# A routed two-expert layer: operands of the ranks and slots in PSUM, rows of eight tiles interleaved in DRAM

## What was changed

Ranks and slots: for k = 1 the mask takes the expert numbers from PSUM and the scan a zero from PSUM (it adds it, where before it took the mask twice with a maximum); for both k the bases of the slots and the sums of rank and base lie in PSUM. Slots become row numbers by shifts and masks, since the rows of eight tiles are now interleaved in DRAM: row p of tile t of a unit of eight lies at p * 8 + t. So a unit of rows loads in packets of 2 KB, and a pair of tiles stores in packets of 512 B. The row numbers come in three parts (1, 3 and 5 of the 9 groups of 7 columns) where they came in nine. A unit of rows is 4 pairs where it was 3; the last unit has a pad pair, which is filled with zeros in `expert_out`.

```diff
-UNIT = 3
+UNIT = 4
+UNITS = -(-PAIRS // UNIT)
+UROWS = 2 * UNIT * P
+CUTS = (0, 1, 4, NG)
...
             def load_rows(h, u):
-                n = h * (PAIRS // UNIT) + u
+                n = h * UNITS + u
                 if n >= RING:
-                    sp.wait_ge(s_rT, UNIT * (n - RING + 1))
-                sp.dma_start(rows_in[:, n % RING], sorted_rows[h][u * (2 * UNIT * P):(u + 1) * (2 * UNIT * P), :].rearrange(
-                    "(t p) r -> p t r", t=2 * UNIT)).then_inc(s_rows[n % RING], 16)
+                    g, v = (n - RING) // UNITS, (n - RING) % UNITS
+                    sp.wait_ge(s_rT, g * PAIRS + min(UNIT * (v + 1), PAIRS))
+                sp.dma_start(rows_in[:, n % RING].rearrange("p q n -> p (q n)"),
+                             sorted_rows[h][u * UROWS:(u + 1) * UROWS, :].rearrange("(p t) r -> p (t r)", t=2 * UNIT)
+                             ).then_inc(s_rows[n % RING], 16)
...
-                while n >= WRING and u <= (n - WRING + 2) // UNIT + 1 and u < 2 * units:
+                ahead = min(n - WRING + 2 + UNIT, 2 * PAIRS - 1)
+                while n >= WRING and u <= unit_of(ahead):
...
                     if l % GL == 0:
                         if k == 0:
                             pool.wait_ge(s_ln2, l // GL + 1)
-                        pool.wait_ge(s_slot, NG * k + l // GL + 1)
+                    if l % GL == 0 and l // GL in CUTS:
+                        pool.wait_ge(s_slot, (len(CUTS) - 1) * k + 1 + CUTS.index(l // GL))
...
-                act.dma_start(expert_out[h][q * (2 * P):(q + 1) * (2 * P), :].rearrange("(t p) d -> p t d", t=2),
+                rows = expert_out[h].rearrange("(u p t) d -> u p t d", p=P, t=2 * UNIT)
+                act.dma_start(rows[q // UNIT, :, 2 * (q % UNIT):2 * (q % UNIT) + 2, :],
                               y_e[:, n % YRING]).then_inc(s_st[n % YRING], 16)
...
-                ch.link(dve.tensor_tensor(m, iota_e[:, :].unsqueeze(2).broadcast_to([P, E, CL]),
+                flat = m.rearrange("p e l -> p (e l)")
+                iota, other = (iota_e[:, :], flat) if k == 0 else (iota_p, zero_p.broadcast_to([P, E * CL]))
+                ch.link(dve.tensor_tensor(m, iota.unsqueeze(2).broadcast_to([P, E, CL]),
                                           top[:, 2 + k:3 + k, span].broadcast_to([P, E, CL]), ALU.is_equal))
-                flat = m.rearrange("p e l -> p (e l)")
-                ch.link(dve.tensor_tensor_scan(rank[k][:, c].rearrange("p e l -> p (e l)"), flat, flat, 0.0,
-                                               ALU.add, ALU.max))
+                ch.link(dve.tensor_tensor_scan(rank[k][:, c].rearrange("p e l -> p (e l)"), flat, other, 0.0,
+                                               ALU.add, ALU.max if k == 0 else ALU.add))
...
+            iota_p, zero_p = ps[:, 6, 0:E], ps[:, 6, E:E + 1]
+            base_p = ps[:, 3, 0:CHUNKS * E].rearrange("p (c e) -> p c e", e=E)
+
+            def rows_of(k, a, z):
+                i = row_i[:, :, a:z]
+                ch.link(dve.tensor_copy(i[:, 0], top[:, 6, a:z]))
+                dve.tensor_scalar(i[:, 1], i[:, 0], 7, 2 * UNIT - 1, ALU.logical_shift_right, ALU.bitwise_and
+                                  ).then_inc(s_dve, 1)
+                dve.tensor_scalar(i[:, 2], i[:, 0], P - 1, 3, ALU.bitwise_and, ALU.logical_shift_left
+                                  ).then_inc(s_dve, 1)
+                dve.tensor_scalar(i[:, 3], i[:, 0], 10, 10, ALU.logical_shift_right, ALU.logical_shift_left
+                                  ).then_inc(s_dve, 1)
+                ch.at = ch.at + 3
+                dve.wait_ge(s_dve, ch.at)
+                ch.link(dve.tensor_tensor(i[:, 1], i[:, 1], i[:, 2], ALU.bitwise_or))
+                dve.tensor_tensor(slot_i[:, k, a:z], i[:, 1], i[:, 3], ALU.bitwise_or).then_inc(s_slot, 1)
...
-                ch.link(dve.scalar_tensor_tensor(out=base, in0=base, scalar=-1.0,
+                ch.link(dve.scalar_tensor_tensor(out=base_p, in0=base, scalar=-1.0,
...
-                    r, m = rank[k][:, c, :, a:a + GL], mask[k][:, c, :, a:a + GL]
+                    m = mask[k][:, c, :, a:a + GL]
                     span = slice(GL * g, GL * (g + 1))
-                    ch.link(dve.tensor_tensor(r, r, base[:, c].unsqueeze(2).broadcast_to([P, E, GL]), ALU.add))
-                    ch.link(dve.tensor_tensor(m, m, r, ALU.mult))
+                    r = ps[:, 4 + g % 2, 0:E * GL].rearrange("p (e l) -> p e l", l=GL)
+                    ch.link(dve.tensor_tensor(r, base_p[:, c].unsqueeze(2).broadcast_to([P, E, GL]),
+                                              rank[k][:, c, :, a:a + GL], ALU.add))
+                    ch.link(dve.tensor_tensor(m, r, m, ALU.mult))
                     ch.link(dve.tensor_reduce(top[:, 6, span], m.rearrange("p e l -> p l e"), AX_X, ALU.add))
-                    dve.tensor_copy(slot_i[:, k, span], top[:, 6, span]).then_inc(s_slot, 1)
+                    if g + 1 in CUTS[1:]:
+                        rows_of(k, GL * CUTS[CUTS.index(g + 1) - 1], GL * (g + 1))
...
             for c in range(CHUNKS):
                 choose(c)
+            ch.link(dve.tensor_copy(iota_p, iota_e[:, :]))
+            ch.link(dve.memset(zero_p, 0.0))
             place(0)
```

More of the change, by code:

```diff
@@ L56, in dve_upto, with unit_of @@
     return sum(j in DVE_HC for j in range(k + 1)) - sum(j + N in DVE_HC for j in range(k + 1, 0))
+def unit_of(n):
+    return (n // PAIRS) * UNITS + (n % PAIRS) // UNIT
 def pool_upto(k):
@@ L76, in build @@
           Wr, br, W1, b1, W2, b2, out):
-    sorted_rows = [nc.dram_tensor(f"sorted_rows{k}", (TILES * P, C), F32, kind="Internal").ap() for k in range(2)]
-    expert_out = [nc.dram_tensor(f"expert_out{k}", (TILES * P, C), F32, kind="Internal").ap() for k in range(2)]
+    sorted_rows = [nc.dram_tensor(f"sorted_rows{k}", (UNITS * UROWS, C), F32, kind="Internal").ap() for k in range(2)]
+    expert_out = [nc.dram_tensor(f"expert_out{k}", (UNITS * UROWS, C), F32, kind="Internal").ap() for k in range(2)]
     packed = nc.dram_tensor("packed", (E, P, WROW), F32, kind="Internal").ap()
@@ L126, in build @@
         gate2 = sb("gate2", [P, L])
+        row_i = sb("row_i", [P, 4, L], I32)
         slot_i = sb("slot_i", [P, 2, L], I32)
@@ L290, in _ @@
                 sp.dma_start(sorted_rows[k].rearrange("(p j t) r -> p j (t r)", p=P, t=2 * UNIT),
-                             pad_rows[:, :].unsqueeze(1).broadcast_to([P, TILES // (2 * UNIT), 2 * UNIT * C])
+                             pad_rows[:, :].unsqueeze(1).broadcast_to([P, UNITS, 2 * UNIT * C])
+                             ).then_inc(s_padw, 16)
+            for k in range(2):
+                sp.dma_start(expert_out[k].rearrange("(u p t) d -> u p t d", p=P, t=2 * UNIT)[UNITS - 1, :, TILES % (2 * UNIT):, :],
+                             pad_rows[:, 0:(2 * UNIT - TILES % (2 * UNIT)) * C].rearrange("p (t d) -> p t d", d=C)
                              ).then_inc(s_padw, 16)
@@ L313, in load_rows @@
             def load_rows(h, u):
-                n = h * (PAIRS // UNIT) + u
+                n = h * UNITS + u
                 if n >= RING:
-                    sp.wait_ge(s_rT, UNIT * (n - RING + 1))
-                sp.dma_start(rows_in[:, n % RING], sorted_rows[h][u * (2 * UNIT * P):(u + 1) * (2 * UNIT * P), :].rearrange(
-                    "(t p) r -> p t r", t=2 * UNIT)).then_inc(s_rows[n % RING], 16)
+                    g, v = (n - RING) // UNITS, (n - RING) % UNITS
[3 more added lines that the diff above has]
+                             ).then_inc(s_rows[n % RING], 16)
             sp.wait_ge(s_pack, 16 * 5)
             sp.wait_ge(s_xT, NG)
-            units = PAIRS // UNIT
             u = 0
@@ L326, in _ @@
                 h, q = n // PAIRS, n % PAIRS
-                while n >= WRING and u <= (n - WRING + 2) // UNIT + 1 and u < 2 * units:
-                    if u % units == 0:
-                        sp.wait_ge(s_disp[u // units], 16 * L)
-                    load_rows(u // units, u % units)
+                ahead = min(n - WRING + 2 + UNIT, 2 * PAIRS - 1)
+                while n >= WRING and u <= unit_of(ahead):
+                    if u % UNITS == 0:
+                        sp.wait_ge(s_disp[u // UNITS], 16 * L)
+                    load_rows(u // UNITS, u % UNITS)
                     u = u + 1
@@ L414, in _ @@
             chunk(NDC - 1, True)
-            pool.wait_ge(s_padw, 32)
+            pool.wait_ge(s_padw, 64)
             for k in range(2):
@@ L568, in rows_T @@
             def rows_T(n):
-                u = n // UNIT
+                u = unit_of(n)
                 pe.wait_ge(s_rows[u % RING], 16 * (u // RING + 1))
@@ L573, in rows_T @@
                     pe.wait_ge(s_rTc, n - 1)
-                pe.transpose(ps[:, n % 2, 0:P], rows_in[:, u % RING, n % UNIT, :], ident[:, :]).then_inc(s_rT, 1)
+                pe.transpose(ps[:, n % 2, 0:P], rows_in[:, u % RING, n % PAIRS % UNIT, :], ident[:, :]).then_inc(s_rT, 1)
             def hidden(n):
```

(4 more changed lines are left out.)

## The program it belongs to

```python
h = tok(x)                       # strided convolution, normalisation, leaky ReLU -> (128, 63, 64)
h = h + attn(layernorm(h))       # a selective scan over 63 steps, 16 states
xf = layernorm(h).reshape(-1, 64)
logits = xf @ Wr + br                                        # 64 experts
topk_logits, topk_idx = jax.lax.top_k(logits, 2)
gates = jax.nn.softmax(topk_logits, axis=1)
for e in range(64):
    y = jax.nn.relu(xf @ W1[e] + b1[e]) @ W2[e] + b2[e]      # 64 -> 128 -> 64
    out = out + combine[:, e:e + 1] * y                      # combine holds the two gates
return h + out
```

## Baseline

| | |
|---|---|
| time, median of 3 runs | 1132.23 us (1130.65 to 1132.6) |
| the profiled execution | 1130.22 us, span 1128.0 us |
| busy, TensorE matmul / VectorE / ScalarE / GpSimd | 560.8 / 615.3 / 318.7 / 553.5 us |
| granted TensorE clock, mean | 0.611 |
| DMA packets, all / under 512 B | 154222 / 102018 |
| scatters L424, 126 | 130.4 us busy |
| gathers L432, 126 | 122.3 us busy |

### One profiled run, no edit

One profiled execution on the slowest core, in us unless ns is written; L12 is line 12 of the kernel. 1 busy time (PEld: TensorE's weight loads), 2 busy tenths in 40 slices (PEclk: granted clock), 3 DMA queues, 4 the chain that ended last, 5 costly groups with the idle time before them and its releaser, 6 DMA issues.

```text
span 1128.0 us, 9114 instructions
## 1 busy us (share of the span) xinstructions
PE 560.8 (50%) x2036; PEld 362.2 (32%) x2036; DVE 615.3 (55%) x1000; ACT 318.7 (28%) x525; POOL 553.5 (49%) x395
## 2 busy tenths in 40 slices
PE   5637036565565565658000210399992009996000
PEld 4637011121121121158000110277771007775000
DVE  1496599989989989859997000133330003335211
ACT  2213824544444444276000000133330003332000
POOL 0012158978898888700487777300017740001775
PEclk9956557888787778855555555555555555555555
DMA  7999980000000000000020121288883218783211
GB/s 267 243 108 74 52 4 1 1 0 0 0 0 0 0 0 0 0 0 1 12 85 26 48 60 53 70 203 198 202 202 68 45 34 201 195 202 95 49 50 43
DMA packets 154222, 81.56 MB, mean 72 GB/s; under 512 B 102018, under 2 KB 148994, under 8 KB 154178
## 3 DMA queue, kind: packets, MB, share of 16 engines
q1 hardware_dynamic: 110514, 64.32, 31.6%
q10 hardware_dynamic: 35600, 8.47, 3.4%
q0 software_dynamic: 8064, 8.27, 3.1%
HBM read 58.31 MB, written 31.13 MB: 79 GB/s over the span
## 4 chain that ended last, share of the span: by engine, by line
PE 28%; POOL 27%; issue 19%; DVE 15%; another core or an unknown queue 4%; ACT 3%; SPq 1%; DMA 1%; POOLq 0%; DVEq 0%; ACTq 0%
PE ps L595 11%; POOL hh_ring L404 9%; PE ps L584 8%; POOL w_ring L383 7%; POOL sorted_rows L424 6%; POOL xt L432 5%; DVE hh_ring L946 3%; PE ps L574 2%; PE ps L456 2%; PE ps L506 2%; PE ps L523 1%; DVE mi L1013 1%; DVE xt L908 1%; DVE w_ring L1001 1%
## 5 line engine op out<-in xcount | busy, mean ns | idle before, releaser
L523 PE MATMUL ps<-hh_ring,ident 128*128 128x512 f32 x272 | 187.4, 827 | 169.1 <-POOL hh_ring L404 101.8
L432 POOL DMA_INDIRECT xt<-expert_out,slot_i x126 | 122.3, 971 | 278.6 <-DMA expert_out<-x_w 240.8
L424 POOL DMA_INDIRECT sorted_rows<-xp,slot_i x126 | 130.4, 1035 | 109.7 <-DVE slot_i L1055 72.5
L383 POOL TENSOR_TENSOR w_ring<-xt,bc 128x1024 f32<-128x1024 f32 x64 | 153.0, 2396 | 35.7 <-issue 35.7
L595 PE MATMUL ps<-x_w 128*128 128x64 f32 x504 | 139.8, 433 | 60.0 <-issue 57.7
L523 PEld LDWEIGHTS ps<-hh_ring,ident 128*128 128x128 f32 x272 | 59.3, 240 | 296.6 <-POOL hh_ring L404 164.9
L404 POOL TENSOR_TENSOR hh_ring<-hh_ring,bc 128x1024 f32<-128x1024 f32 x56 | 131.8, 2354 | 41.9 <-DVE hh_ring L946 41.9
L1082 DVE TENSOR_SCALAR x_w<-ps,x_w 128x128 f32<-128x128 f32 x126 | 44.2, 351 | 193.1 <-PE ps L584 102.1
L946 DVE TENSOR_TENSOR_SCAN hh_ring<-ps,w_ring 128x1024 f32<-128x1024 f32 x64 | 145.7, 2277 | 0.1
L595 PEld LDWEIGHTS ps<-x_w 128*128 128x128 f32 x504 | 116.6, 321 | 88.4 <-issue 85.5
L584 PE MATMUL ps<-x_w 64*128 64x128 f32 x504 | 100.8, 498 | 80.9 <-issue 80.9
(11 more groups left out here) (153 smaller groups left out, 606.3 us busy)
## 6 DMA issues: line engine op xcount, KB each, us to landing
x_w<-packed SPq DMA_DIRECT2D x252, 128.5 KB
sorted_rows<-pad_rows SPq DMA_DIRECT2D x2, 4032.0 KB, 19.2
x_w<-sorted_rows SPq DMA_DIRECT2D x42, 192.0 KB
expert_out<-x_w ACTq DMA_DIRECT2D x126, 64.0 KB
packed<-in_L_ffn_W SPq DMA_DIRECT2D x3, 2048.0 KB, 47.2
x_w<-in_x SPq DMA_DIRECT2D x7, 448.0 KB, 9.8
packed<-in_L_ffn_b SPq DMA_DIRECT2D x1, 2048.0 KB, 77.4
sorted_rows<-xp,slot_i POOLq DMA_INDIRECT x126
```

The costliest lines, as they stand in the source:

```text
L383: pool.tensor_tensor(w_ring[:, k % 4, :].rearrange("p (d s) -> p d s", s=S), up3[:, bass.ds(c * DC, DC), :], bc[:, k:k + 1, :].broadcast_t ...
L424: pool.indirect_dma_start(out=sorted_rows[k], out_offset=bass.IndirectOffsetOnAxis(ap=slot_i[:, k, l:l + 1], axis=0), in_=xp1[:, l, 0:C], ...
L432: pool.indirect_dma_start(out=y[:, l, :], out_offset=None, in_=expert_out[k], in_offset=bass.IndirectOffsetOnAxis(ap=slot_i[:, k, l:l + 1] ...
L523: last = pe.matmul(ps[:, i, :], ident[:, :], hh_ring[:, buf, i * BANK:(i + 1) * BANK], start=(k < 0), stop=(k == N - 1), skip_group_check= ...
```

## On the chip

The edit hardly moved the run time (+0.49%).

The change made the kernel slower: 1136.46 us (median of 9 runs, 1134.23 to 1138.49) against 1131.15 us (10 runs of the kernel before); ratio 1.0049, 95% interval 1.0037 to 1.0060. The profiled execution took 1136.78 us, its span is 1134.8 us.

The account below looks back on a forecast made before the run. GpSimd's scatters were taken to bound the first dispatch, and TensorE the undisturbed experts, which crawl while GpSimd scatters or gathers. 1132 - 6.5 (scatters) - 5 (fewer packets) = 1121 us, range 1094 to 1129.

Parts of the forecast that it names:

- Step 1: Dispatch: one scan operand in PSUM frees GpSimd's scatters, 8.2 us, less 1.7 us of added index arithmetic, net -6.5 us.
- Step 2: After the scatters: both dispatches, and so all that follows, move ahead by up to 8.2 us.
- Step 3: Crawls beside scatters and gathers: 416 packets for 768 let more pairs pass, -15 us, of which a third counted, -5 us.
- Step 4: Undisturbed expert stretches: smaller DMA work buys nothing, since TensorE is full there.
- The other side: Stretch not from the second SBUF operand, crawls indifferent to packets: only added index arithmetic remains, 1134 us; slower given 0.06.

## Review

### Why the prediction was wrong

The forecast was 1121 us (1094 to 1129, faster); measured was 1136.46 us, 0.49% slower.

**Main cause.** With VectorE's operands in PSUM, the hand-offs between engines (a step waiting for the semaphore that another step raises) start to crawl beside GpSimd's scatters much earlier than before. It goes with a pile-up: the trace first loses records of the scatters' semaphore increments, and then hand-offs slow down (VectorE's own steps to 1.4 us each). In the changed kernel it begins at 558 us, not at 640, and until it has drained the experts crawl; so they come to full pace, a pair of tiles every 1.99 us, later (728.1 us, with pair 4, for 726.0, with pair 7) although the scatters end 5.5 us earlier. All of the change but the interleaved rows took 1134.26 us (ratio 1.0033, interval 1.0015 to 1.0050); the interleaved rows with their larger packets alone took 1133.03 us (1.0022, interval 1.0007 to 1.0038). Together that is 0.55%, and the whole change measured 0.49%. But the parts don't add up in general: with the mask and the scan alone on PSUM operands the kernel took 1135.68 us (1.0037), and the changed kernel with these two back on SBUF operands took 1139.88 us (1.0075). Either of the two kinds of PSUM operands is enough for a pile-up before the experts start. How the scatters slow the hand-offs is not shown.

Nearly all of the loss is there when the seventh pair of tiles is through. From the profiled executions: end of the scatters, first pair at full pace and its time, how long after the scatters' end that is (drain), how long before their end the last scatter with at least 15 of its 16 records starts (age of the pile-up), and how much later than in the kernel before pair 7 and the span's end come, all in us. "Rank" is the mask and the scan of choice 1; "cuts" are the parts in which the slots are handed to GpSimd, three in the changed kernel and nine before:

| kernel | scatters end | full pace | drain | age | pair 7 | span |
|---|---|---|---|---|---|---|
| before | 717.5 | pair 7, 726.0 | 8.5 | 79 | 0 | 0 |
| layout alone | 720.7 | pair 7, 729.3 | 8.6 | 79 | +3.3 | +1.5 |
| changed, rank back on SBUF operands | 721.3 | pair 4, 733.2 | 11.9 | 117 | +12.2 | +11.8 |
| changed, pause of GpSimd | 722.5 | pair 4, 735.0 | 12.6 | 129 | +14.0 | +13.8 |
| before, rank on PSUM operands | 711.9 | pair 5, 726.3 | 14.4 | 140 | +4.2 | +4.8 |
| contiguous, PSUM rank, SBUF slots, three cuts | 713.1 | pair 4, 725.8 | 12.7 | 140 | +5.5 | +4.7 |
| all but the layout | 710.8 | pair 5, 727.3 | 16.5 | 151 | +4.6 | +5.6 |
| changed, loads held back | 710.8 | pair 1, 727.2 | 16.4 | 151 | +11.5 | +11.0 |
| changed | 712.0 | pair 4, 728.1 | 16.1 | 152 | +7.5 | +6.8 |
| all but the layout, nine cuts | 711.9 | pair 4, 728.0 | 16.1 | 153 | +6.3 | +5.5 |

The drain goes with the age of the pile-up: 8.5 us after 79 us, 16.1 us after 152, about a tenth each time (0.09 to 0.11 in the ten kernels). For the changed kernel the scatters end 5.5 us earlier, the drain is 7.6 us longer and three pairs of 1.99 us are still to be done: -5.5 + 7.6 + 6.0 = +8.1 us, and at pair 7 it is +7.5; the span ends 6.8 us later.

**Step 1: the lock-outs go, the scatters end earlier. Right.** The lock-outs are the stretches in which VectorE's scans hold up GpSimd's scatters. The scatters' busy time went from 130.4 to 122.7 us and the last one ends 5.5 us earlier; 6.5 had been forecast. The first scatter starts 2.2 us later (551.24 for 549.05), for which 1.7 had been put. With one operand of the scan in PSUM the scatter beside it takes 0.97 us, not 2.63. The Trainium skill says in "SBUF — State Buffer", section "SBUF: two separate sides", that VectorE and GpSimd share a pair of ports under an exclusive lock, and that a VectorE operation with two SBUF inputs takes it too, against a GpSimd operation that reads SBUF; for the scan the trace agrees, by these two numbers. For shorter operations it doesn't show: beside the slots' additions and products of choice 0, with two SBUF inputs and 0.63 us each, all but the first two scatters before the scans took 0.96 to 0.99 us in the kernel before.

**Step 2: "and so all that follows, move ahead". Wrong, the step that decided.** The forecast took the experts' start at full pace to follow the last scatter at a fixed distance. In the kernel before it came 8.5 us after, in the changed kernel 16.1 us after. With only the mask and the scan on PSUM operands the scatters ended 5.6 us earlier, and full pace came at 726.3 us for 726.0, with two pairs fewer done: 1.0037. The 8.2 us that were to be won had, with the slots on SBUF operands, kept the pile-up away until the experts began: with the mask and the scan alone on PSUM operands records are missing from 573 us, and not from 640. So in the kernel before the first three pairs slipped through (bias added at 645.5, 648.6 and 657.7 us); in the changed kernel the first came at 675.9.

**What starts the pile-up early** is settled as to the part of the change. With the slots on PSUM operands records go missing from one of the scatters 6 to 9 on, with either layout and either number of cuts; with them on SBUF operands they go missing for good at the weight loads (573 us) if the rank is on PSUM operands, and at 640 if it isn't. A pause of 12.6 us of GpSimd clears it, and VectorE then runs on the same PSUM operands without gaps. Why VectorE's work on SBUF operands holds it off stays open: GpSimd's pace is nearly the same with either (1.273 and 1.272 us from scatter to scatter, scatters 4 to 17 of the two contiguous kernels with SBUF slots and with PSUM slots and nine cuts).

**Step 3: fewer packets quicken the crawls, 5 us. Wrong.** It rested on the DMA share of 16 to 21% and the guess that transfers set the pace there. The number of packets doesn't: beside the first gathers six pairs pass in 79 us with either packet size, and with the layout alone TensorE does 16.22 us of work beside choice 1's scatters, the same as before. Once the crawl is under way, a hand-off of TensorE to ScalarE takes 8 to 13 us beside the gathers, whatever the packets. The fourth of these copies starts 12.9 us after its transposition ends in both kernels; first the kernel before, then the changed one:

```profile
872.54 0.42 PE L574 MATMUL ps<-ident,x_w 128*128 128x128 f32 x1
885.85 0.28 ACT L757 ACTIVATE x_w<-ps 128x128 f32<-128x128 f32 x1 [14.28 <-issue]
```

```profile
880.00 0.42 PE L589 MATMUL ps<-ident,x_w 128*128 128x128 f32 x1
893.31 0.28 ACT L772 ACTIVATE x_w<-ps 128x128 f32<-128x128 f32 x1 [14.28 <-issue]
```

So the 5 us were not there.

**Step 4: at full pace smaller DMA work buys nothing. Right.** The share fell from 0.81 to 0.71, and TensorE stayed full (116.9 of 117 us) at a granted clock of 0.50, the 1.2 GHz level, in both kernels.

**The other side.** The strongest case against was put at 1134 us, from the index arithmetic alone. The layout alone took 1133.03 us, so that cost is real (2 to 3 us, with the row numbers worked out in nine parts and not in three); but the changed kernel took 1136.46, and the later full pace that makes the difference was not foreseen.

### What to carry to other kernels

A wait that the profile shows on a busy engine can be what keeps another path free; before it is taken away, look at what runs slow whenever that engine runs at full pace, here the hand-offs beside GpSimd's scatters and gathers. Where the experts are idle beside such a stretch at a low DMA share, look at who hands on to whom and how long that takes, before larger packets are built. Moving the end of a stage earlier pays only if what waits for it really starts at a fixed distance; check where full pace begins, not only where the stage ends.

### What the runs showed of the hardware

Beside GpSimd's back-to-back indirect transfers the hand-offs between engines can fall into a crawl: 1.4 us for each of VectorE's own steps, 3.8 us for three increments at once, 8 to 14 us from TensorE to ScalarE, about 4 us for each issue of a weight load (14 in 54.63 us). The timeline of the changed kernel shows one: the products of the hidden layer end at 679.9, the ReLU that waits for them starts at 689.3.

```profile
679.12 0.80 PE L599 MATMUL ps<-x_w 64*128 64x128 f32 x4 [11.67 <-issue]
689.29 0.37 ACT L780 ACTIVATE x_w<-ps,x_w 128x128 f32<-128x128 f32 x1 [10.27 <-remote]
```

The scatters themselves land on time (the first rows are loaded about 2 us after the last scatter of choice 0 starts, before and after), and full pace comes back only 8.5 to 16.5 us after the last of them. The trace loses records of increments too, and begins to before the hand-offs slow down: with the mask and the scan alone on PSUM operands from 573 us, and VectorE shows no slow hand-off until 616.

Whether the crawl belongs to the increments themselves or to the recording of them can't be told from these runs: the profiled execution and the others agree in time (1136.78 and 1136.46 us). The Trainium skill says in "NOTIFIC — the notification-queue block", section "7.1 Overflow: three behaviours, one of which stalls the engine", that a full queue of such records drops the new one, writes over the oldest or holds back whoever sends it, depending on how it is set. Missing records would be one of the first two and slow hand-offs the third; no run here shows which of them, if any, is at work.
